# Self attention: projections rotated in pairs, low parts of the value blocks on GpSimd

### What does this kernel compute?

```
resid = layernorm(x)
q, k, v = resid @ Wq, resid @ Wk, resid @ Wv          # 512, 128, 128 wide
q = q * cos + rotate_half(q) * sin;  k likewise
att = where(causal, q @ k.T / sqrt(16), -inf)         # by head
x = x + (softmax(att) @ v) @ Wo
```

### What does the change do?

Value and key, then two and two query blocks, are projected into the halves of one bank, signalled together, rotated as one (512 columns for the queries), and split as one by ScalarE and GpSimd. From the second quarter on all of these use one bank. The two subtractions of 64x64 that make the low parts of a batch's value blocks go from VectorE to GpSimd, behind the scaling of the probabilities and behind waits for GpSimd's own earlier work. The four zeroed tiles become one, in which the weight windows overlap. Rotary rows are turned two at a time.

```diff
-NPROJ, NROPE = 2 + J, 1 + J
+NPROJ, NROPE, NPAIR = 2 + J, 1 + J, 3
+VW = P - 2 * D1
...
-            vd = [[sb(early, f"vd{h}{i}", [P, 4 * (P + 32)], F32R) for h in "hl"] for i in range(2)]
+            vd = sb(early, "vd", [P, 3 * (3 * VW + P) + 4 * P], F32R)
...
-        fetches = {11: [0, 1], 12: [2, 3], 13: [4], 14: [5, 6], 15: [7]}
-        row_turns = {12: [0], 13: [1, 2], 14: [3, 4], 15: [5, 6], 16: [7]}
+        fetches = {11: [0, 1], 12: [2, 3], 13: [4, 5], 14: [6, 7]}
+        row_turns = {12: 0, 13: 1, 14: 2, 15: 3}
...
-        def diagonal(v, e):
-
-            return v[e * T:(e + 1) * T, :].rearrange("p (a w) -> p a w", w=P + 32)[:, :, e * D1:(e + 1) * D1]
+        def blocks_at(n, h):
+            return (n % 2 * 2 + h) * (3 * VW + P)
+
+        def diagonal(n, h, e):
+
+            a = blocks_at(n, h)
+            return vd[e * T:(e + 1) * T, a:a + 4 * P].rearrange("p (a w) -> p a w", w=P)[:, :, e * D1:(e + 1) * D1]
+
+        def window(n, h, q):
+
+            a = blocks_at(n, h) + VW * q
+            return vd[:, a:a + P]
+
+        def bank1(s, u):
+
+            return PJ[0] if s else PJ[u % 2]
+
+        def query_pair(v, u):
+
+            return v[:, :, 2 * u - 2:2 * u, :].rearrange("p b j t -> p j b t")
...
-            def project1(s, n):
-
-                m = NROPE * s
-                if n == 0:
+            def project1(s, u):
+
+                if u == 0:
                     pe.wait_ge(ln_lo, 2 * (s + 1))
-                if s == 0:
-                    pe.wait_ge(w_lo, n + 1)
-                if n == 2:
+                if s or u == 2:
+                    pe.wait_ge(a1.bank_free, NPAIR * s + u if s else 1)
+                if (u == 1 and s) or (u == 2 and s == 0):
                     pe.wait_ge(a1.vT, s + 1)
-                elif n > 2 or s:
-                    pe.wait_ge(a1.bank_free, m + n - 2 if n > 2 else m - 1 + n)
-                for k in range(NK):
-                    t = passes(PJ[n % 2][:, 0:QT], [h[n][:, k, :] for h in w_pieces], [h[:, k, quarter(s)] for h in xT],
-                               k == 0, k == NK - 1)
+                for e in range(2):
+                    n = 2 * u + e
+                    if s == 0:
+                        pe.wait_ge(w_lo, n + 1)
+                    for k in range(NK):
+                        t = passes(bank1(s, u)[:, e * QT:(e + 1) * QT], [h[n][:, k, :] for h in w_pieces],
+                                   [h[:, k, quarter(s)] for h in xT], k == 0, k == NK - 1)
                 t.then_inc(a1.proj, 1)
...
                 for q in range(4):
-                    t = passes(o, [h[:, q * P:(q + 1) * P] for h in vd[n % 2]], [h[:, :, q, :] for h in pT1[n % 2]], q == 0, q == 3)
+                    t = passes(o, [window(n, h, q) for h in range(2)], [h[:, :, q, :] for h in pT1[n % 2]], q == 0, q == 3)
...
-            def turn_rows(r):
-
-                pe.wait_ge(row_ld[r], 16)
-                if r >= 2:
-                    pe.wait_ge(table, r - 1)
+            def turn_rows(i):
+
+                if i:
+                    pe.wait_ge(table, i)
                 else:
-                    pe.wait_ge(a1.bank_free, NROPE * NQ)
-                for c in range(2):
-                    t = nc.tensor.transpose(PJ[r % 2][:, tok(c)], rope_rows[r % 4][:, c * P:(c + 1) * P], ident)
+                    pe.wait_ge(a1.bank_free, NPAIR * NQ)
+                for r in (2 * i, 2 * i + 1):
+                    pe.wait_ge(row_ld[r], 16)
+                    for c in range(2):
+                        t = nc.tensor.transpose(PJ[0][:, tok(r % 2 * 2 + c)], rope_rows[r % 4][:, c * P:(c + 1) * P], ident)
                 t.then_inc(row_T, 1)
...
                 if ahead:
-                    project1(s + 1, 2 * u)
-                for r in row_turns.get(n, [])[:1]:
-                    turn_rows(r)
+                    project1(s + 1, u)
+                if n in row_turns:
+                    turn_rows(row_turns[n])
                 if 0 <= n - 3 < B:
                     attend1(n - 3)
-                if ahead:
-                    project1(s + 1, 2 * u + 1)
-                for r in row_turns.get(n, [])[1:]:
-                    turn_rows(r)
...
-            def high1(s, n):
-                m = NROPE * s + n
+            def high1(s, u):
+                m = NPAIR * s + u
                 act.wait_ge(a1.rope, m + 1)
-                src = rot[m % 2][:, 0:QT]
-                if n == 0:
-                    rounded(k1[s % 2][0][:, :], src).then_inc(a1.part_h, 1)
+                if u == 0:
+                    rounded(k1[s % 2][0][:, :], rot[m % 2][:, 0:QT]).then_inc(a1.part_h, 1)
                 else:
-                    rounded(q1[s % 2][0][:, :, n - 1, :], src.rearrange("p (b t) -> p b t", t=T)).then_inc(a1.part_h, 1)
+                    rounded(query_pair(q1[s % 2][0], u), rot[m % 2][:, :].rearrange("p (j b t) -> p j b t", j=2, t=T)).then_inc(a1.part_h, 1)
...
-            def keep_rows(r):
-                act.wait_ge(row_T, r + 1)
-                nc.scalar.activation(cos2[:, tok(r)], PJ[r % 2][:, 0:P], ACT.Copy)
-                nc.scalar.activation(sin2[:, tok(r)], PJ[r % 2][:, P:2 * P], ACT.Copy).then_inc(table, 1)
+            def keep_rows(i):
+                act.wait_ge(row_T, i + 1)
+                rows = PJ[0][:, :].rearrange("p (r c t) -> p r c t", r=2, c=2)
+                for c, o in enumerate((cos2, sin2)):
+                    t = nc.scalar.activation(o[:, quarter(i)].rearrange("p (r t) -> p r t", r=2), rows[:, :, c, :], ACT.Copy)
+                t.then_inc(table, 1)
...
-            def low1(s, n):
-                m = NROPE * s + n
+            def low1(s, u):
+                m = NPAIR * s + u
                 pool.wait_ge(a1.part_h, m + 1)
-                src = rot[m % 2][:, 0:QT]
-                if n == 0:
+                if u == 0:
+                    src = rot[m % 2][:, 0:QT]
                     o, h = (v[:, :] for v in reversed(k1[s % 2]))
                 else:
-                    src = src.rearrange("p (b t) -> p b t", t=T)
-                    o, h = (v[:, :, n - 1, :] for v in reversed(q1[s % 2]))
+                    src = rot[m % 2][:, :].rearrange("p (j b t) -> p j b t", j=2, t=T)
+                    o, h = (query_pair(v, u) for v in reversed(q1[s % 2]))
                 rest_of(o, src, f32(h)).then_inc(a1.part_l, 1)
+
+            def value_blocks_lo(n):
+                s, u = n // QB, n % QB
+                pool.wait_ge(vd_hi, n + 1)
+                for e in range(2):
+                    v = v1[s % 2][e * T:(e + 1) * T, u, :].rearrange("p (a e d) -> p a e d", e=2, d=D1)[:, :, e, :]
+                    t = rest_of(diagonal(n, 1, e), v, f32(diagonal(n, 0, e)))
+                t.then_inc(a1.vd, 1)
+                pool.wait_ge(a1.vd, n + 1)
...
                 if ahead and u in (1, 2, 3):
-                    low1(s + 1, 2 * (u - 1))
+                    low1(s + 1, u - 1)
                 if 0 < n < B - 1:
                     key_blocks(n + 1)
                 if 0 <= n - 1 < B - 1:
                     normalize1(n - 1)
-                if ahead and u in (1, 2):
-                    low1(s + 1, 2 * u - 1)
+                if 0 <= n - 2 < B:
+                    if n < B:
+                        pool.wait_ge(a1.prob, 2 * n)
+                    elif n == B:
+                        pool.wait_ge(w_lo, 2 * NPROJ)
+                    else:
+                        pool.wait_ge(ln_rstd, stats[n - 1] + 1)
+                    for r in fetches.get(n - 1, []):
+                        pool.wait_ge(row_ld[r], 16)
+                    value_blocks_lo(n - 2)
...
-            def rotate1(s, n):
-
-                m = NROPE * s + n
-                ps = PJ[(n + 1) % 2][:, 0:QT].rearrange("p (b t) -> p b t", t=T)
-                part = sin_part[:, 0:QT].rearrange("p (b t) -> p b t", t=T)
-                r = rot[m % 2][:, 0:QT]
-                dve.wait_ge(a1.proj, NPROJ * s + n + 2)
+            def rotate1(s, u):
+
+                m = NPAIR * s + u
+                cols = slice(0, HT) if u else slice(0, QT)
+                ps = bank1(s, u)[:, slice(0, HT) if u else slice(QT, HT)].rearrange("p (b t) -> p b t", t=T)
+                nb = 2 * QB if u else QB
+                part = sin_part[:, cols].rearrange("p (b t) -> p b t", t=T)
+                r = rot[m % 2][:, cols]
+                dve.wait_ge(a1.proj, m + 1)
+                if u == 0:
+                    dve.wait_ge(a1.vT, s + 1)
                 if m >= 2:
                     dve.wait_ge(a1.part_l, m - 1)
-                tt(r.rearrange("p (b t) -> p b t", t=T), ps, bcast(cos1, QB, 1), ALU.mult).then_inc(a1.rot_a, 1)
+                tt(r.rearrange("p (b t) -> p b t", t=T), ps, bcast(cos1, nb, 1), ALU.mult).then_inc(a1.rot_a, 1)
                 if m:
                     dve.wait_ge(a1.rope, m)
-                tt(part[64:128], ps[0:64], bcast(sin1[0:64], QB, 1), ALU.mult).then_inc(a1.rot_a, 1)
```

(79 more changed lines are left out.)

### What does the profiler show before the change?

How to read it: one execution, slowest core, us unless ns; L and a number is a source line. 1 busy time by engine, 2 the same in 40 slices (tenths; PEclk the granted TensorE clock), 3 DMA queues, 4 the chain that set the end, 5 groups by cost and what they waited for, 6 DMA issues and landing times.

```text
span 817.5 us, 14080 instructions
## 1 busy us (share of the span) xinstructions
PE 725.5 (89%) x5022; PEld 585.4 (72%) x5024; DVE 606.9 (74%) x984; ACT 364.5 (45%) x950; POOL 526.9 (64%) x470
## 2 busy tenths in 40 slices
PE   5768898669599999999999999999999999999583
PEld 5657796458487877878787787877778787777461
DVE  6887879985576768677686867767676776768887
ACT  3587688644334334244434424443342443434332
POOL 4764656755769468566855956776595577656246
PEclk9998999978889999999999999999999999999796
DMA  8000000023040201201010020101102010000002
GB/s 316 2 1 1 1 1 14 20 71 117 0 142 1 79 1 51 77 0 51 10 67 13 38 77 0 51 32 45 43 8 77 0 51 13 0 26 2 1 20 84
DMA packets 9519, 32.80 MB, mean 40 GB/s; under 512 B 1297, under 2 KB 1425, under 8 KB 7057
## 3 DMA queue, kind: packets, MB, share of 16 engines
q1 hardware_dynamic: 9104, 31.37, 11.0%
q0 software_dynamic: 384, 1.05, 0.5%
HBM read 30.32 MB, written 2.10 MB: 40 GB/s over the span
## 4 chain that ended last, share of the span: by engine, by line
PE 53%; DVE 23%; POOL 11%; issue 8%; ACT 3%; DMA 1%; SPq 0%; POOLq 0%; DVEq 0%; ACTq 0%
PE bank L338 13%; PE bank L340 12%; PE bank L339 12%; PE bank L536 6%; POOL rot_sb L1072 3%; DVE o2l_sb L1306 2%; DVE vdl_sb L1296 2%; PE both L565 2%; POOL xn_sb L957 2%; POOL q2l_sb L957 2%; PE bank L455 2%; DVE rot_sb L1289 1%; DVE pT1l_sb L1362 1%; POOL rest_sb L957 1%; POOL k2l_sb L957 1%
## 5 line engine op out<-in xcount | busy, mean ns | idle before, releaser
L338 PE MATMUL bank<-xTh_sb,wqh_sb 128*128 128x512 f32 (+1 forms) x320 | 122.5, 383 | 1.1 <-DVE xn_sb L1282 0.6
L340 PE MATMUL bank<-xTh_sb,wql_sb 128*128 128x512 f32 (+1 forms) x320 | 119.3, 373 | 0.0
L339 PE MATMUL bank<-xTl_sb,wqh_sb 128*128 128x512 f32 (+1 forms) x320 | 119.2, 372 | 0.0
L338 PE MATMUL bank<-woh_sb,o2h_sb 128*128 128x512 f32 x256 | 106.5, 416 | 13.7 <-DVE o2l_sb L1306 13.7
L339 PE MATMUL bank<-wol_sb,o2h_sb 128*128 128x512 f32 x256 | 101.8, 398 | 0.0
L340 PE MATMUL bank<-woh_sb,o2l_sb 128*128 128x512 f32 x256 | 101.8, 398 | 0.0
L1277 DVE TENSOR_TENSOR rot_sb<-bank,cos_sb 128x512 f32<-128x512 f32 x80 | 55.3, 691 | 54.6 <-PE bank L340 22.9
L1312 DVE TENSOR_TENSOR x_sb<-x_sb,bank 128x512 f32<-128x512 f32 x64 | 43.9, 686 | 57.6 <-PE bank L340 57.1
L1095 POOL TENSOR_TENSOR s_sb<-s_sb,rs_sb 128x512 f32<-128x512 f32 x30 | 30.7, 1043 | 73.7 <-DVE rs_sb L1418 73.7
L338 PEld LDWEIGHTS bank<-woh_sb,o2h_sb 128*128 128x128 f32 x256 | 48.6, 190 | 32.5 <-issue 16.7
L338 PEld LDWEIGHTS bank<-xTh_sb,wqh_sb 128*128 128x128 f32 x320 | 60.2, 188 | 14.7 <-issue 1.7
(11 more groups left out here) (222 smaller groups left out, 2377.9 us busy)
## 6 DMA issues: line engine op xcount, KB each, us to landing
wq_raw_sb<-wq SPq DMA_DIRECT2D x9, 1024.0 KB, 6.9
wo_raw_sb<-wo SPq DMA_DIRECT2D x8, 1024.0 KB, 4.8
wv_raw_sb<-wv SPq DMA_DIRECT2D x9, 256.0 KB, 2.8
wk_raw_sb<-wk SPq DMA_DIRECT2D x9, 256.0 KB, 3.0
x_sb<-x SPq DMA_DIRECT2D x8, 256.0 KB, 7.5
wq_raw_sb<-ctxT SPq DMA_DIRECT2D x2, 1024.0 KB, 4.9
out<-x_sb SPq DMA_DIRECT2D x8, 256.0 KB, 2.0
s_sb<-mask SPq DMA_DIRECT2D x4, 128.0 KB, 4.7
```

The costliest lines, as they stand in the source:

```text
L338: nc.tensor.matmul(o, lhs[0], rhs[0], start=first, stop=False)
L339: nc.tensor.matmul(o, lhs[0], rhs[1], start=False, stop=False)
L340: return nc.tensor.matmul(o, lhs[1], rhs[0], start=False, stop=last)
```

### How long did it take before?

| what | before |
| --- | --- |
| median of three runs | 819.22 us (818.13 to 819.29) |
| the profiled execution, its own time | 819.38 us |
| its span in the trace | 817.5 us |
| TensorE busy | 725.5 us (89%) |
| VectorE busy | 606.9 us (74%) |
| ScalarE busy | 364.5 us (45%) |
| GpSimd busy | 526.9 us (64%) |

### What was predicted before the run?

The prediction took VectorE to set the pace in the second half of self attention; 7 us in late turns, 3 us earlier and 2 us for pairs made 12 us, 819.2 to about 807 us, range 798 to 816 us.

### Did it help?

The kernel now needs 0.97% less time.

| what | before | after |
| --- | --- | --- |
| median of four runs | 819.25 us (818.13 to 819.47) | 811.29 us (809.01 to 811.98) |
| ratio after to before | | 0.9903, 95% interval 0.9886 to 0.9919 |
| the profiled execution, its own time | 819.38 us | 811.49 us |
| its span | 817.5 us | 809.7 us |
| VectorE busy | 606.9 us | 582.4 us |

The kernel became faster by 8.0 us; forecast were 12, with a range of 798 to 816 us.

What follows compares the result with a forecast made beforehand.

Steps and rivals of the forecast that it cites:

- VectorE as the bound: Second half of self attention: VectorE sets the pace, busy 18.81 of 20 us from 140 to 160 us.
- the move as the main term: Self attention: 32 value-block subtractions leave VectorE for GpSimd, gaining 7 us in late turns and 3 us before.
- 3 earlier: Before the late turns: half of the chain's 5 to 6 us in value blocks is gained, 3 us.
- The price on GpSimd: GpSimd in each late turn: two subtractions add at most 1.5 us, bounded by 0.73 us for a 128x256 one.
- The slow case: GpSimd takes over a microsecond per narrow block, its turn passes 10 us: 822 us; slower had chance 0.08.
- Seven us in the late turns: Four or five turns from 139 to 180 us: each shrinks by some 1.5 us, not 2.8, as GpSimd reaches 8.1 to 8.9.
- Two us for the pairs: Rotations in self attention: each of eight pairs saves 0.6 us, about half of them on the chain, 2 us.

### Why was the prediction right, and which terms were off?

**The main cause.** The low parts of the value blocks, two subtractions of 64x64 in each turn (one batch of the loop), went from VectorE to GpSimd: this move alone took the kernel from 819.75 to 808.84 us, 10.9 us. The rest of the change without the move, above all the projections rotated in pairs, gave 3.1 us. Together they gave 8.0 us, as putting value and key into one bank brought a wait that costs about 5.

**VectorE as the bound, and the move as the main term: right in size, the split between early and late turns was not.** Forecast were 10 us for the move, 7 in the late turns and 3 earlier; alone it measured 10.9. But with the move alone turn 12 started 5.2 us earlier than before (134.82 to 129.58 us), and from there to the low parts of the second half of the context, in front of the cross attention, 5.0 us more came (64.6 to 59.6). Of the 5 to 6 us that the chain of waits held in value blocks ahead of turn 12 the prediction took half, as TensorE is busy all of 100 to 120 us; with the move alone nearly all of it came back. That the sum came out near is in part luck: too little early met too much late.

**The price on GpSimd: too high, harmlessly.** It was bounded by 0.73 us for each subtraction and measured 0.36. The slow case, narrow blocks of over a microsecond on GpSimd, didn't occur.

**Seven us in the late turns, as GpSimd's turn would cap them: the size missed, and for another reason.** From turn 12 to 15 the whole change gained 1.1 us (30.3 to 29.2), and 2.8 more up to the second half of the context. The prediction took the 2.8 us of a turn's subtractions as work that leaves. Most of it was VectorE standing behind GpSimd's key blocks (the masked keys of the next batch) and its scaling of the probabilities. VectorE before the change, in turn 4 with GpSimd idle and in turn 12:

```profile
68.84 0.44 DVE L1296 TENSOR_TENSOR vdl_sb<-v_sb,vdh_sb 64x64 fp32r<-64x64 f32 x2
...
139.21 3.11 DVE L1296 TENSOR_TENSOR vdl_sb<-v_sb,vdh_sb 64x64 fp32r<-64x64 f32 x2
```

GpSimd beside the second:

```profile
138.96 1.04 POOL L994 TENSOR_TENSOR kdl_sb<-k1l_sb,const_sb 128x512 fp32r<-128x512 f32 x1
139.96 2.04 POOL L1002 TENSOR_TENSOR wo_raw_sb<-wo_raw_sb,rs_sb 128x512 f32<-128x512 f32 x2
```

When the subtractions are gone, the next VectorE operation that is exposed to this wait takes it over: the layer normalization, 0.54 us before, took 2.96, 2.17 and 2.62 us in turns 12 to 14. With the subtractions put back in front of it, it was 0.54 us again; with most of GpSimd's key blocks left out in these turns, 1.41, 0.54 and 0.89. In the first of these turns it began at 136.18 us while GpSimd made a key block, and it ended at 139.14, when the scaling behind that had ended at 138.86; in the other two it also ended 0.29 us behind the scaling. The Trainium skill's page "SBUF — State Buffer", section "Who interferes with whom", says that VectorE and GpSimd share a port pair, that a VectorE instruction with two SBUF inputs contends for it and a tensor_scalar such as the normalization can, and that the later one blocks; the trace agrees, 0.54 against 2.96 us, but here the wait lasted through several of GpSimd's instructions.

The normalization is not all of the missing time. From turn 12 to 15 the move alone took 27.0 us and the whole change 29.2, and with value and key in two banks it was 29.2 too, so the rest of the change costs some 2 us there that aren't the shared bank's. The prediction gave the rotary rows, turned two at a time, no term. TensorE's wait for them was 6.4 us, against 4.4 before and 5.6 with the move alone. With two turns instead of one between fetch and turning the kernel took 808.86 us instead of 811.29; as the normalizations shifted with that edit too, the share of the rows stays open.

**Two us for the pairs: the size was fair, but a price was missing.** With the values of the later quarters in a bank of their own the change took 806.35 us, 2.5 us below the move alone. As value and key share a bank, the key's rotation waits for ScalarE's copy of the values, and the prediction didn't price that. ScalarE reaches that copy only behind its exponentials, so VectorE stood 3.64 us at 65 us and 3.09 us at 104 us, where before the change it stood 2.02 and 1.29; turns 3 to 9 took 53.5 us before and after, and 48.0 us without the wait. Added to the move alone, the wait raised 808.84 to 814.28 us. The Trainium skill's page "PSUM — Partial Sum Buffer", section "PSUM bank collisions raise a hardware error", asks that two engines' accesses to the same partitions of one bank be ordered, reads included; that is the reason for the wait, and no run here shows what happens without it.

So the sum was 12 us and 8.0 came: 4.0 instead of 7 from turn 12 on, and 3.6 instead of 5 before it. The second is the smaller miss only because two errors met there: without the wait turn 12 starts 7.8 us earlier than before (134.82 to 127.06), more than the 5 forecast, and the wait took 4.2 of them.

### What carries over to other kernels?

Before an operation is moved for its length in the profile, ask how much of that length is a wait for another engine: the same pair of subtractions at 0.44 us in one turn and 3.11 in another is mostly wait in the second, and the next operation that is exposed to that wait inherits it. When results for two readers are put into one bank, price the order that this forces between the readers, above all where one of them comes late in its own program. Parts of a change don't add up: here the larger part alone was worth more than the whole.

### What did the runs show of the hardware?

A VectorE normalization of 128x512 from SBUF to SBUF takes 0.54 us, and in the changed kernel up to 2.96 us beside a back-to-back run of GpSimd operations; it waits for more than the one that is under way (from 136.18 to 139.14 us, through the rest of a key block to 136.87 and two scalings to 138.86). VectorE's operations that read PSUM beside the same GpSimd work kept their length: the low part of the probabilities took 1.28 us a pair in turns 12 to 14 of every kernel shown. GpSimd subtracts 64x64 in 0.36 us and multiplies 128x64 in 0.30; VectorE takes 0.44 us for two such subtractions with GpSimd idle and took 3.11 beside its run.
